# Normalising a softmax on ScalarE, out of the scores' PSUM bank, in place of VectorE

### What does this kernel compute?

```python
scores = jnp.einsum('bhqd,bhkd->bhqk', qs, ks) * SCALE
attn = jax.nn.softmax(scores, axis=-1)
out = jnp.einsum('bhqk,bhkd->bhqd', attn, v)
out = out.transpose(0, 2, 1, 3).reshape(b, t, H * VD)
return out @ wo
```

### What does the change do?

ScalarE writes the exponentials back into the scores' own bank S. VectorE still takes the reciprocal of the row sums (`invert`). ScalarE then copies S to `probs`, scaled by the reciprocal of each row. The bank S is now free for the next head's scores when this copy is done, not when the exponential is; `probs` has to be free (transposed for the head before) when the copy starts, not when the exponential does.

```diff
 def scores(n, t):                       # TensorE
     if n:
-        pe.wait_ge(s["exp_done"], QT * (n - 1) + t + 1)
+        pe.wait_ge(s["probs_done"], QT * (n - 1) + t + 1)
...
 def softmax(n, t):                      # ScalarE
     act.wait_ge(s["max_done"], QT * n + t + 1)
+    act.activation(S[t][:, :], S[t][:, :], ACT.Exp, bias=neg_max[:, n % 2, t:t + 1], scale=1.0,
+                   accum_out=total[:, n % 2, t:t + 1]).then_inc(s["exp_done"], 1)
+
+def normalise(n, t):
+    act.wait_ge(s["inv_done"], QT * n + t + 1)
     if n:
         act.wait_ge(s["turned"], QT * (n - 1) + t + 1)
-    act.activation(probs[:, t, :], S[t][:, :], ACT.Exp, bias=neg_max[:, n % 2, t:t + 1], scale=1.0,
-                   accum_out=total[:, n % 2, t:t + 1]).then_inc(s["exp_done"], 1)
+    act.activation(probs[:, t, :], S[t][:, :], ACT.Copy, scale=inv[:, n % 2, t:t + 1])\
+       .then_inc(s["probs_done"], 1)
...
 def period(n):                          # ScalarE
     if n:
         keep_values(n - 1)
+    if n + 1 < H:
+        normalise(n + 1, 0)
     if n % 2 == 0 and 0 < j - 2:
         split_vo(j - 2, 1)
     if n + 1 < H:
         softmax(n + 1, 1)
     if n % 2 == 0 and j < PAIRS:
         keep_q(j)
     if n % 2 == 1 and j < PAIRS:
         keep_k(j)
+    if n + 1 < H:
+        normalise(n + 1, 1)
     keep_latent(n)
...
-def normalise(n, t):                    # VectorE
+def invert(n, t):
     dve.wait_ge(s["exp_done"], QT * n + t + 1)
     dve.reciprocal(inv[:, n % 2, t:t + 1], total[:, n % 2, t:t + 1]).then_inc(s["inv_done"], 1)
-    dve.wait_ge(s["inv_done"], QT * n + t + 1)
-    dve.tensor_scalar(probs[:, t, :], probs[:, t, :], inv[:, n % 2, t:t + 1], None, ALU.mult)\
-       .then_inc(s["probs_done"], 1)
```

More of the change, by code:

```diff
@@ L763, in _ @@
             keep_q(1)
+            for t in range(QT):
+                normalise(0, t)
             copy_rotated_keys()
@@ L888, in period @@
                 if n + 1 < H:
-                    normalise(n + 1, 0)
+                    invert(n + 1, 0)
                 if n:
@@ L899, in period @@
                 if n + 1 < H:
-                    normalise(n + 1, 1)
+                    invert(n + 1, 1)
                 if n % 2 == 1 and n // 2 + 2 < PAIRS:
@@ L952, in _ @@
             row_max(0, 1)
-            normalise(0, 0)
-            normalise(0, 1)
+            invert(0, 0)
+            invert(0, 1)
             dve.wait_ge(s["rows_kept"], 1)
```

### What did one profiled run look like?

One profiled execution on the slowest core, in us unless ns is written; L12 is line 12 of the kernel. 1 busy time (PEld: TensorE's weight loads), 2 busy tenths in 40 slices (PEclk: granted clock), 3 DMA queues, 4 the chain that ended last, 5 costly groups with the idle time before them and its releaser, 6 DMA issues. The chain is left out here.

```text
span 307.7 us, 4345 instructions; the slowest of 8 cores (297.8 to 307.7 us)
## 1 busy us (share of the span) xinstructions
PE 277.0 (90%) x1477; PEld 226.1 (73%) x1477; DVE 224.8 (73%) x412; ACT 160.2 (52%) x331; POOL 144.8 (47%) x101
## 2 busy tenths in 40 slices
PE   5696977999899999999989699999889988999992
PEld 5694556876686878888968577654668967998882
DVE  0669779756747798999997744473662899999945
ACT  1358694853753939575857652432564451440332
POOL 1223359357156292948391756432240625764430
PEclk9687685788888888888888899955999999999999
DMA  6980043204406430302000314800004167824101
GB/s 139 261 283 14 32 130 112 100 6 127 152 9 152 123 104 0 93 12 78 25 2 0 100 38 153 265 2 1 0 0 120 56 194 206 272 72 136 69 2 68
DMA packets 15154, 28.55 MB, mean 93 GB/s; under 512 B 2614, under 2 KB 5366, under 8 KB 15132
## 3 DMA queue, kind: packets, MB, share of 16 engines
q1 hardware_dynamic: 15132, 28.27, 31.4%
HBM read 26.82 MB, written 0.52 MB: 89 GB/s over the span
## 5 line engine op out<-in xcount | busy, mean ns | idle before, releaser
L856 DVE TENSOR_SCALAR probs<-probs,inv 128x512 f32<-128x512 f32 x32 | 34.7, 1086 | 1.1
L1007 POOL TENSOR_TENSOR wvo_lo<-wvo_raw,wvo_hi 128x1280 fp32r<-128x1280 f32 x8 | 23.3, 2912 | 20.2 <-ACT wvo_hi L632 20.2
L1512 POOL TENSOR_TENSOR gu_lo<-gu_raw,gu_hi 128x1536 fp32r<-128x1536 f32 (+1 forms) x8 | 26.5, 3309 | 9.2 <-ACT gu_hi L1502 6.9
L1627 PE MATMUL GU<-xT_hi,gu_hi 128*128 128x256 f32 x112 | 28.5, 287 | 2.3 <-issue 1.8
L645 ACT ACTIVATE probs<-X,neg_max 128x512 f32<-128x512 f32 x32 | 22.0, 688 | 12.7 <-DVE neg_max L849 12.3
L1627 PE MATMUL GU<-xT_hi,gu_lo 128*128 128x256 f32 x112 | 28.0, 283 | 0.0
L399 PE MATMUL TR<-ident,probs 128*128 128x128 f32 x128 | 23.2, 313 | 4.9 <-DVE probs L856 4.8
L233 POOL TENSOR_TENSOR q_lo<-q_rot,q_hi 128x512 fp32r<-128x512 f32 x8 | 10.2, 1276 | 36.3 <-ACT q_hi L614 36.3
L861 DVE TENSOR_TENSOR pT_lo<-TR,pT_hi 128x512 fp32r<-128x512 f32 x32 | 21.8, 684 | 7.4 <-ACT pT_hi L652 7.4
L1627 PEld LDWEIGHTS GU<-xT_hi,gu_hi 128*128 128x128 f32 x112 | 21.4, 191 | 4.1 <-issue 3.1
L399 PEld LDWEIGHTS TR<-ident,probs 128*128 128x128 f32 x128 | 17.7, 158 | 8.7 <-DVE probs L856 5.8
(11 more groups left out here) (370 smaller groups left out, 850.5 us busy)
## 6 DMA issues: line engine op xcount, KB each, us to landing
gu_raw<-in_wgu_dram SPq DMA_DIRECT2D x6, 1024.0 KB, 8.4
wvo_raw<-in_wvo_dram SPq DMA_DIRECT2D x8, 640.0 KB, 5.2
dn_raw<-in_wdn_dram SPq DMA_DIRECT2D x6, 512.0 KB, 5.8
wqk_raw<-in_wqk_dram SPq DMA_DIRECT2D x8, 320.0 KB, 7.7
stage<-in_xwkv_dram SPq DMA_DIRECT2D x2, 1024.0 KB, 7.5
stage<-in_x_dram SPq DMA_DIRECT2D x2, 512.0 KB, 8.7
stage<-in_xwq_dram SPq DMA_DIRECT2D x1, 1024.0 KB, 7.5
stage<-in_xwo_dram SPq DMA_DIRECT2D x1, 1024.0 KB, 7.0
```

The lines of the kernel that those rows point to most:

```text
L856: dve.tensor_scalar(probs[:, t, :], probs[:, t, :], inv[:, n % 2, t:t + 1], None, ALU.mult)\
L1007: pool.tensor_tensor(wvo_lo[:, j % 2, :], wvo_raw[:, j % 2, :], f32(wvo_hi[:, j % 2, :]), ALU.subtract)\
L1512: pool.tensor_tensor(gu_lo[:, k % 2, 0:POOL_D, 0:width(k)], gu_raw[:, k % 2, 0:POOL_D, 0:width(k)], f32(gu_hi[:, k % 2, 0:POOL_D, 0:width( ...
L1627: mm = pe.matmul(GU[k % 2 * HT + a][:, u * NQ:(u + 1) * NQ], lhsT, rhs, start=i == 0, stop=i == len(steps) - 1)
```

### How long did it take before?

| quantity | value |
|---|---|
| time, median of 3 runs | 303.56 us (302.17 to 305.23) |
| span of the profiled execution, slowest core (core 3) | 307.7 us |
| spans of the 8 cores in it | 297.8 to 307.7 us |
| busy: TensorE, VectorE, ScalarE, GpSimd | 277.0, 224.8, 160.2, 144.8 us |
| core 3 from 100 to 140 us: TensorE, VectorE, ScalarE, GpSimd busy | 39.4, 36.0, 29.0, 24.5 us |
| core 3 from 100 to 140 us: granted TensorE clock | 0.81 of full speed |

### Faster or slower?

Change in run time: +2.8%.

The changed kernel takes 311.94 us (median of 4 runs, 310.03 to 312.56), the kernel before in the same comparison 303.37 us (302.17 to 305.23). The ratio is 1.028, with a 95% interval of 1.022 to 1.034: slower, by 8.6 us.

What follows compares the result with a forecast made beforehand. The prediction took TensorE to bound the kernel where the change acts. Losses of 3.6 and 3 us, 6.6 us, against 2.4 us of waits won back gave about 4 us slower, 307.5 us, range 299.5 to 314.

Steps and rivals of the forecast that it cites:

- TensorE bounds, and only 4.8 us of waits can come back.: Slowest core, 100 to 140 us: TensorE busy 39.4 of 40 us; its three waits for normalised probabilities, 50 to 175 us, total 4.8.
- ScalarE gets about 19 us more.: ScalarE takes over 32 passes, priced at 595 ns like its 128x512 PSUM copy; 6.5 us of it falls in 40 us.
- The second normalisation, behind the key copies, loses 0.6 us in six odd periods, 3.6 us.: Odd periods copying keys: second normalisation ends near 118.75, its transposes started at 118.15; 0.6 us lost in each, 3.6 us.
- 0.5 us in each of the six through later copies of the transposed probabilities, 3 us.: Same six odd periods: ScalarE's later copies of the turned scores lose about 0.5 us more in each, 3 us.
- Half of the 4.8 us of waits come back, 2.4 us.: TensorE's waits for normalised probabilities: half of 4.8 us won back, 2.4 us, as ScalarE also comes late in even periods.
- The rival, 299 us by VectorE's freed time: Freed VectorE hands on row maxima and split scores earlier, ScalarE's work fits its idle time: 299 us; faster by over 1%: 0.23.
- The long multiplications of the kernel before: VectorE's normalising multiplication: 0.49 us undisturbed, 2.38 us in another period, mean 1086 ns; long ones probably make TensorE's long waits.
- the two losses in the sum: Odd periods: 3.6 us by the second normalisation behind key copies, 3 us through later copies of the turned scores; 6.6 us together.

### Why was the prediction right in direction and wrong in size?

The forecast was 4 us slower (307.5 us); it became 8.6 us slower (311.94 us).

The main cause: ScalarE's added passes, 22.0 us in all, stand in its fixed order ahead of its copy of the weighed latent. VectorE takes that copy in order and stood still for it 14.3 us in the changed kernel, 0.4 us before. Behind that wait it ran, in four of the periods, its passes for the means of the cross-attention weights, and only then came to the transposed probabilities, for whose low part TensorE's value product waits: 8.5 us in all, before 1.2, and 5.5 us of it between the first transposes of heads 4 and 15, before 1.2. With the passes for the means moved ahead of the latent, and ScalarE untouched, that wait of 5.5 us fell to 1.4 and 1.2 us on two cores, 5.0 of the 6.4 us that the change adds between these two transposes were gone, and the kernel took 305.74 us. What this edit would give the kernel before was not tried; TensorE waited 1.6 us for low parts in the same stretch there. A part of the lateness is that the passes which take off these means ran longer themselves, 6.4 us for the four against 3.9 before on core 0.

That it takes the length of the added passes, and not the new hand-over, two kernels show. Copies of about the same length, whose results nobody reads, put in the same places of the kernel before, made it 310.03 and 312.03 us, though by other waits, as VectorE waited only 1.9 us for the latent there. With the normalisation cut to 64 of 512 columns and all waits kept, the stretch from head 4 to head 15 was 82.3 to 83.7 us against 84.7 to 85.5 us before, although VectorE still stood still 11.9 us for the latent.

Point by point:

- "TensorE bounds, and only 4.8 us of waits can come back." Right that little could come back, although VectorE lost 30 us of work. The rows came from a core at a clock of 0.81 there. On core 0, at 1.00, TensorE was busy 36.6 us of the 40 and not 39.4, and waited 6.5 us for the probabilities and not 4.8.
- "ScalarE gets about 19 us more." 22.0 us: 689 ns each and not 595 ns. In the 40 us from 100 to 140 it is 31.9 us busy, on the same core before 26.4, 5.4 more against 6.5 forecast. A pair of periods took 15.7 to 16.1 us there on the core that was read, not 14.8, so 40 us hold about ten passes and not eleven. A small error.
- "The second normalisation, behind the key copies, loses 0.6 us in six odd periods, 3.6 us." The wait is there, about 1.0 us each in three such periods from 110 to 150 us on core 0. But taking it away gives nothing back: with the normalisation put ahead of the query and key copies the wait fell from 6.9 to 2.2 us in all, and the kernel still took 312.73 us.
- "0.5 us in each of the six through later copies of the transposed probabilities, 3 us." This is the term that was mis-sized, and the step that failed. It followed the delay along ScalarE alone. The wait for what follows from those copies rose by 7.3 us (1.2 to 8.5), as VectorE's order, which the prediction left out, made it longer; with that order changed, most of the rise between heads 4 and 15 was gone.
- "Half of the 4.8 us of waits come back, 2.4 us." The waits for VectorE's multiplication, 6.5 us, are gone, but 6.9 us for ScalarE's copy stand in their place, those behind the key copies among them. Taken together with the 3.6 us of the odd periods, the forecast was 1.2 us more of this wait, and 0.4 us more was measured; so the miss does not lie here.
- The rival, 299 us by VectorE's freed time, did not come about: VectorE spent that time waiting for ScalarE.

The direction came from the right kind of cause, delays behind passes that ScalarE issues in order, and yet it was in part luck: of the two losses in the sum, one gave nothing back when its wait was taken away, and the other, the one that counts, was put at less than half of what was measured.

The long multiplications of the kernel before, which the forecast priced, met a pass of GpSimd. One of 2.41 us began on core 0 at 118.03 us, while GpSimd's pass over the output weights ran from 117.21 to 120.16; another took 0.49 us where GpSimd was idle. The Trainium skill, "GPSIMD Engine Reference", section "Specifications", says that GpSimd's SBUF interfaces are shared with VectorE and that VectorE's passes in a two-port mode or with two SBUF inputs contend there; the trace agrees, with a multiplication that ends 0.28 us after GpSimd's pass. In the changed kernel this collision of the multiplication is gone, but another VectorE pass, the one that takes off the means, met more of GpSimd's passes: one that began on core 0 at 124.76 us took 1.86 us, in the same period before 0.96 us, and each of the four ended 0.55 us after a pass of GpSimd.

The last head adds about 1.4 us in another way, not through the passes for the means. On core 0 the latent's high part, a weight copy, a copy for the cross attention, a table load (1.28 us) and a square root stand between the last normalisation and the last copies of transposed probabilities, which start 5.4 us after the head's first transpose (168.15 to 173.53), before 3.8 us (161.40 to 165.19). TensorE waits 1.5 us there for ScalarE's normalisation and 2.7 us for the low part; before, it waited 2.5 us at the same place for VectorE's multiplication, so the 2.7 us are not all new. From the head's first transpose to the end of its last weighing of latents it takes 8.9 to 10.3 us (8 cores), before 7.5 to 8.5 us (4 cores). In the kernel with the means moved ahead it is 9.0 and 9.3 us, which goes with a part of the 2.7 us that this kernel still takes over the kernel before; that part was not tested by itself.

### What carries over to other kernels?

Before moving a pass to the engine with the lowest share of busy time, write down what that engine issues behind the pass, and who takes each of those results in order. A pass of 0.69 us costs what the longest queue behind it loses, on whichever engine that is, and an engine that has been relieved may spend its time waiting for the engine that was loaded, as VectorE did here. Where the move is wanted all the same, the work that needs nothing of the late result goes ahead of the wait for it: here that one edit took back 5.0 of 6.4 us between heads 4 and 15, and the kernel was still slower than before.

### What did the runs show of the hardware?

- After a stop of TensorE its granted clock fell in some places and not in others. On core 0 of the changed kernel the value product waited 2.7 us; from the second microsecond after that stop the clock is half of full speed, 1.2 and not 2.4 GHz, and the last weighing of latents falls into it. On core 1 the value product waited the same 2.7 us at 172.92, and the clock was 1.00 in each microsecond from 172 to 178. The kernel before has such a fall too: on core 0 TensorE waited 2.5 us until 164.49, and the clock was 0.50 from 165 to 167 us. Stretches of 1 us (length, then busy of TensorE, its weight load, VectorE, ScalarE and GpSimd, then the granted clock, DMA share and GB/s):

```profile
core 0: us, PE busy (x) PEld busy (x) DVE busy (x) ACT busy (x) POOL busy (x), PEclk, DMA share, GB/s
...
175.00:176.00 1.00, 1.00 (x7) 0.88 (x8) 0.43 (x1) 0.39 (x1) 0.12 (x1) 0.98 1.00 385
176.00:177.00 1.00, 1.00 (x7) 1.00 (x7) 0.95 (x3) 0.00 (x0) 0.00 (x0) 0.50 1.06 412
177.00:178.00 1.00, 1.00 (x6) 0.78 (x5) 0.33 (x1) 0.00 (x0) 0.00 (x0) 0.50 0.21 80
```

- TensorE's wait for the context weights to land differs from core to core: in the changed kernel it was 1.77 us on core 0 and 0.2 to 1.1 us on the other seven, in the kernel before 0.23 us on core 0 and up to 0.75 us on three others at a clock of 0.93 or more. So core 0's longer stretch, 93.7 us, is in part this wait.
- ScalarE's exponential into its own PSUM bank took 659 ns in the mean, into SBUF 686 ns on core 0 before. The Trainium skill, "ScalarE: Activation LUTs", section "Step-by-step: what each stage is for", says that ScalarE writes PSUM faster than SBUF; the trace agrees, by 27 ns.
